# Softmax of four attention layers: ScalarE takes the exponential head by head from PSUM, with its row sum

**Profile.** One profiled execution on the slowest core, in us unless ns is written; L12 is line 12 of the kernel. 1 busy time (PEld: TensorE's weight loads), 2 busy tenths in 40 slices (PEclk: granted clock), 3 DMA queues, 4 the chain that ended last, 5 costly groups with the idle time before them and its releaser, 6 DMA issues.

```text
span 606.5 us, 6310 instructions
## 1 busy us (share of the span) xinstructions
PE 495.2 (82%) x2060; PEld 341.3 (56%) x2060; DVE 406.2 (67%) x939; ACT 230.8 (38%) x449; POOL 199.7 (33%) x133
## 2 busy tenths in 40 slices
PE   4867678789888999899898995885686678999894
PEld 3545455557666666555564662564554446677572
DVE  3989988977775454362555338787988976743454
ACT  3341554435534343364342432443442345302102
POOL 3215633353432325224242224552143334400001
PEclk9986999979997999899997998997987979899998
DMA  8900000000000000000003000000000000000000
GB/s 324 400 4 0 1 1 1 0 1 1 2 0 1 0 2 0 0 1 18 1 1 138 1 0 1 1 0 2 1 1 0 0 1 1 1 0 1 0 2 35
DMA packets 3055, 14.27 MB, mean 24 GB/s; under 512 B 720, under 2 KB 1104, under 8 KB 2640
## 3 DMA queue, kind: packets, MB, share of 16 engines
q1 hardware_dynamic: 2016, 12.97, 5.4%
q10 hardware_dynamic: 1008, 0.91, 0.5%
HBM read 13.35 MB, written 0.52 MB: 23 GB/s over the span
## 4 chain that ended last, share of the span: by engine, by line
PE 53%; DVE 27%; ACT 10%; issue 6%; POOL 2%; DMA 1%; POOLq 0%; SPq 0%; DVEq 0%; ACTq 0%
PE TB L1362 9%; PE SC L1236 7%; PE MB L1265 5%; DVE mx L954 4%; PE SC L1337 4%; PE SC L1336 4%; PE SC L1335 4%; DVE probs L960 4%; ACT probs L691 3%; PE TB L1252 3%; PE SC L1399 2%; PE SC L1401 2%; PE SC L1400 2%; ACT PT L702 2%; DVE PT L1100 2%
## 5 line engine op out<-in xcount | busy, mean ns | idle before, releaser
L572 POOL TENSOR_TENSOR probs<-probs,rden 128x1232 f32<-128x1232 f32 x32 | 72.3, 2258 | 163.1 <-DVE rden L974 163.1
L1100 DVE SCALAR_TENSOR_TENSOR PT<-SC,col,PT 128x512 f32<-128x512 f32 x64 | 48.0, 749 | 80.7 <-ACT PT L748 61.6
L1236 PE MATMUL SC<-Kp,xnT 128*128 128x385 f32 (+1 forms) x192 | 92.8, 595 | 6.3 <-ACT xnT L685 2.9
L1252 PE MATMUL TB<-sqw,probs 128*128 128x128 f32 x320 | 50.6, 293 | 47.5 <-ACT PT L702 34.8
L691 ACT ACTIVATE probs<-probs 128x770 f32<-128x770 f32 x64 | 42.2, 710 | 99.7 <-DVE probs L960 99.7
L1362 PE MATMUL TB<-PT,w 128*128 128x512 f32 x128 | 69.0, 621 | 10.6 <-DVE PT L1100 10.6
L1265 PE MATMUL MB<-PT,Vp 128*128 128x256 f32 (+1 forms) x320 | 74.8, 391 | 0.0
L1335 PE MATMUL SC<-x_part,w_hi 128*128 128x512 f32 x128 | 73.8, 576 | 0.0
L1252 PEld LDWEIGHTS TB<-sqw,probs 128*128 128x128 f32 x320 | 37.2, 145 | 64.1 <-ACT PT L702 42.4
L748 ACT ACTIVATE PT<-SC,col 128x512 f32<-128x512 f32 x64 | 43.9, 687 | 74.8 <-PE SC L1337 74.8
L1265 PEld LDWEIGHTS MB<-PT,Vp 128*128 128x128 f32 (+1 forms) x320 | 63.4, 199 | 14.4 <-issue 6.0
(11 more groups left out here) (186 smaller groups left out, 768.1 us busy)
## 6 DMA issues: line engine op xcount, KB each, us to landing
w<-w_in SPq DMA_DIRECT2D x1, 4096.0 KB, 15.1
kv<-kv_in SPq DMA_DIRECT2D x4, 512.0 KB, 8.1
w<-w_in SPq DMA_DIRECT2D x1, 2048.0 KB, 19.6
kv<-w_in SPq DMA_DIRECT2D x1, 2048.0 KB, 7.6
sqw<-sqw_in SPq DMA_DIRECT2D x1, 808.0 KB, 12.4
x<-x_in SPq DMA_DIRECT2D x1, 512.0 KB, 3.8
out<-x SPq DMA_DIRECT2D x2, 256.0 KB, 2.0
row<-row_in ACTq DMA_DIRECT2D x1, 378.5 KB, 6.8
```

The costliest lines, as they stand in the source:

```text
L572: pool.tensor_tensor(pv, pv, rden[:, k % 3, :].rearrange("p (h a) -> p h a", a=1) .broadcast_to([P, H, SK]), ALU.mult).then_inc(probs_read ...
L1100: dve.scalar_tensor_tensor(out=gg[:, j % 2, :], in0=SC[2 * (j % 2)][:, :], scalar=col[:, bass.ds(e * 2 * FT + (COL["b1"][0] + j), 1)], in1 ...
L1236: ins = pe.matmul(dst, q, Kp[l % 2][:, u * B // U, SK * h0:SK * h1], start=True, stop=not masked)
L1252: ins = pe.transpose(TB[n % 2][0:m, P * (c - c0):P * (c - c0) + P], probs[:, k % 3, k0:k0 + m], ident)
```

**Starting point.**

- measured, median of 3: 607.95 us
- profiled execution, span: 606.5 us
- TensorE matmul busy: 495.2 us (82%)
- VectorE busy: 406.2 us (67%)
- ScalarE busy: 230.8 us (38%)
- GpSimd busy: 199.7 us (33%)
- VectorE busy from 50 to 80 us, all attention: 28.26 of 30 us
- VectorE busy from 230 to 260 us, all experts: 13.74 of 30 us
- the chain that ended last, by engine: PE 53%, DVE 27%, ACT 10%, issue 6%
- transposes of one tile and their copies, undisturbed: begun at 125.85 us, last copy over at 128.05 us

**Task.**

```python
q = (xn @ w_q).reshape(B, SQ, NUM_HEADS, DIM_HEAD)
scores = jnp.einsum('bqhd,bkhd->bhqk', q * SCALE, k)
attn = jax.nn.softmax(scores, axis=-1)
out = jnp.einsum('bhqk,bkhd->bqhd', attn, v).reshape(B, SQ, INNER)
...
x = x + jnp.tanh(g_xattn[0]) * _L0_xattn_ref(...)   # and so on: attention, feed-forward, four times
```

**Change tried.** VectorE still takes the maxima of the three banks, then writes their negatives to a small new tensor `nmx`. ScalarE runs one exponential for each head, straight from PSUM to `probs`, with the head's column of `nmx` as bias; `accum_out` sums its row into `den`. The subtraction and the two row sums on VectorE go. A score bank is now given back by ScalarE after the last exponential that reads it.

```diff
+        nmx = sb("nmx", [P, 3, H])
...
# scalar, item X
-                    for c, (k0, k1) in enumerate(HALVES):
-                        act.wait_ge(scores_taken, 3 * k + 2 + c)
-                        act.activation(probs[:, k % 3, k0:k1], probs[:, k % 3, k0:k1],
-                                       ACT.Exp).then_inc(exp_ready, 1)
+                    r = k % 3
+                    act.wait_ge(max_ready, k + 1)
+                    if k >= 3:
+                        act.wait_ge(pt_full, 3 * (k - 2))
+                    for c, (h0, h1) in enumerate(HEADS):
+                        for h in range(h0, h1):
+                            ins = act.activation(probs[:, r, SK * h:SK * h + SK],
+                                                 bank(item[1:], c)[:, SK * (h - h0):SK * (h - h0) + SK], ACT.Exp,
+                                                 bias=nmx[:, r, h:h + 1], accum_out=den[:, r, h:h + 1])
+                        ins.then_inc(scores_taken, 1)
...
# vector, item S
-                        dve.wait_ge(pt_full, 3 * (k - 2))
-                    for c, (h0, h1) in enumerate(HEADS):
-                        dve.tensor_tensor(
...
-                            ALU.subtract).then_inc(scores_taken, 1)
+                        dve.wait_ge(scores_taken, 3 * (k - 2))
+                    dve.tensor_scalar(nmx[:, r, :], mx[:, r, :], -1.0, None, ALU.mult).then_inc(max_ready, 1)
...
# vector, item N
-                    for c, (k0, k1) in enumerate(HALVES):
-                        dve.wait_ge(exp_ready, 2 * k + 1 + c)
-                        ins = dve.tensor_reduce(den[:, r, k0 // SK:k1 // SK],
-                                                probs[:, r, k0:k1].rearrange("p (h k) -> p h k", k=SK),
-                                                AX.X, ALU.add)
-                    link(ins)
+                    dve.wait_ge(scores_taken, 3 * (k + 1))
                     dve.reciprocal(rden[:, r, :], den[:, r, :]).then_inc(rden_ready, 1)
```

More of the change, by code:

```diff
@@ L29 @@
 HEADS = [(0, 5), (5, 10), (10, 16)]
-HALVES = [(0, SK * HEADS[1][1]), (SK * HEADS[1][1], HK)]
 CH = [(c, min(P, HK - c)) for c in range(0, HK, P)]
@@ L436, in build @@
         scores_taken = sem("scores_taken")
-        exp_ready = sem("exp_ready")
+        max_ready = sem("max_ready")
         rden_ready = sem("rden_ready")
@@ L957, in _ @@
                     if k >= 3:
-                        dve.wait_ge(pt_full, 3 * (k - 2))
-                    for c, (h0, h1) in enumerate(HEADS):
-                        dve.tensor_tensor(
-                            probs[:, r, SK * h0:SK * h1].rearrange("p (h k) -> p h k", k=SK),
-                            bank(item[1:], c)[:, 0:SK * (h1 - h0)].rearrange("p (h k) -> p h k", k=SK),
-                            mx[:, r, h0:h1].rearrange("p (h a) -> p h a", a=1).broadcast_to([P, h1 - h0, SK]),
-                            ALU.subtract).then_inc(scores_taken, 1)
+                        dve.wait_ge(scores_taken, 3 * (k - 2))
+                    dve.tensor_scalar(nmx[:, r, :], mx[:, r, :], -1.0, None, ALU.mult).then_inc(max_ready, 1)
                 elif kind == "N":
```

**Estimate beforehand.** Bound: a tile's handoffs in a row, closing through ScalarE, 12 us where 10.7 stood. 1 to 1.5 us more on about 28 tiles gave some 37 us more, so 645 us, 80% range 612 to 685.

**Effect.** Run time went up by 16.4%.

The changed kernel takes 710.13 us (701.29 to 711.16), the kernel before 607.84 us in the same comparison: a ratio of 1.164, 95% interval 1.156 to 1.173. That is 102 us slower; the forecast was 645 us with a range up to 685. The profile after is of the execution of 701.29 us, so it shows 93 of these 102 us (spans 606.5 and 699.5).

What follows compares the result with a forecast made beforehand.

Steps and rivals of the forecast that it cites:

- VectorE's lost work: Subtraction and sums leave VectorE, about 3.1 us a tile; shortens the path only where VectorE is last to finish.
- The size of the exponentials: A tile's exponentials on ScalarE: estimated 5 to 7 us in all, growing ScalarE by about 4 to 5 us.
- 318 ns for one head with bias: One head's exponential on ScalarE: some 237 ns for 77 columns plus 81 for bias; 5.1 us a tile without overlap.
- The loop: Attention: exponentials, inverse, GpSimd's multiplication, transposes with copies, other ScalarE items, next exponentials; 12 us a tile where 10.7 stood.
- Small exponentials that overlap with a nearly free row sum: Rival on ScalarE: about 3.7 us a tile, VectorE's 3.1 us off the path in half the tiles, near 580 us; faster 0.13.

**Why the direction was right and the size was wrong.**

The main cause: the exponentials of a tile grew from 1.32 us to 5.01 us on ScalarE, and the whole of that went onto the path. With the waits and the VectorE work of the changed kernel, but three exponentials a tile without bias and row sum (1.32 us), the kernel took 582.1 us; with sixteen and their row sums (5.01 us) it took 710.1 us. That is 128 us for 32 tiles, 4.0 us a tile, for 3.7 us more of exponentials.

- VectorE's lost work shortens the path only where VectorE is the last to finish: right, but the forecast counted nothing for it. In the run of 582.1 us VectorE lost the subtractions and sums, 98 us busy, while ScalarE's exponentials stayed as long as before, and the time fell by 27.6 us. The 128 us less these 28 are the 100 us of the whole change; that is the same runs taken in two steps and proves nothing more.
- The size of the exponentials, which the prediction put at 5 to 7 us a tile with 6 in the sum: too high by one microsecond, and not the error. The trace has 5.01 us. Its 318 ns for one head with bias lies at the low end of the single rows (317 to 447 ns with the row sums put back on VectorE), but they overlap: sixteen took 3.55 us, 0.22 us each. The read of the row sum added 0.09 us a head.
- The Trainium skill, page "ScalarE: Activation LUTs", section "What ACT_TABLE_LOAD costs", gives about 280 ns + 0.833 ns an element for an ACTIVATE with a bias column and an overlap of some 93 ns; as an estimate that is 344 - 93 = 251 ns a head, 4.0 us a tile. The trace has less, 0.22 us a head and 3.55 us a tile.
- The loop was the step that failed. The prediction ran it from the exponentials through the inverse, GpSimd's multiplication and the transposes with their copies to the next exponentials. It made this 12 us with exponentials of 6 us, against 10.7 us of one tile before, and so charged 1 to 1.5 us a tile. With the 1.3 us of before the same sum is 7.3 us: it gave the exponentials 3.4 us of slack, and most of their growth was to be hidden. The runs show no such slack. 3.7 us more of exponentials cost 4.0 us a tile, and the tiles took 10.0 to 10.1 us before and 12.9 to 13.4 us after.
- That loop was not the binding one. In the chain of the changed kernel GpSimd has 1%, and of the 81.1 us that TensorE stood before transposes, 74.0 were for ScalarE's copies and 7.1 for the multiplication. In 14 of the 31 steps from tile to tile the order even puts the next exponentials ahead of the tile's own copies. The path runs along the in-order engines instead: exponentials, then ScalarE's copies of the tile before, the transposes and next scores behind them on TensorE, the next transposes and copies, the next exponentials; and in the steps between through a neighbour's projection and VectorE's update, norm and maxima. The exponentials stand in it with 22% of 699.5 us, 153 us, against 3.4% of 606.5 us, 21 us, before.
- The length is paid in two ways. Unused copies of about 3.4 us a tile, put on ScalarE in the kernel before as ballast, cost 68 us when they stood behind the exponentials, and 123 us when they stood ahead of them. The second holds up VectorE too, which waits for the exponentials at the sums (125 us where 12.5 were) with its later items behind. The changed kernel has this wait at its inverse, 163.7 us. Had the prediction's loop been the binding one, the ballast behind would have been nearly free, since it ran during the tile's own sums, inverse and multiplication.
- That the score banks come back later, after ScalarE instead of VectorE, is not needed for the loss. With the banks given back by VectorE as before and only the exponentials long, the kernel took 730.8 us. A share of it is not excluded: TensorE waited 16.2 us for banks that exponentials held in the changed kernel.
- Small exponentials that overlap with a nearly free row sum, at 3.7 us a tile, were to the prediction the way to a faster kernel, 580 us. Without the row sum they took 3.55 us, but with the sums back on VectorE that kernel still took 669.1 us. The 582 us came only at 1.32 us a tile.

Open is how much of the loss is TensorE's own: for nearly the same count of matmuls in the first attention stretch it was busy 139.8 us in place of 126.8, at a mean granted clock of 0.82 in place of 0.89. It stood idle longer in between, 74 us of this stretch in place of 34. In the chain TensorE has 44% of 699.5 us, 308 us, after the change and 53% of 606.5 us, 321 us, before, so the chain gives no sign that its longer busy time made the loss. That was not tried apart; nor is it shown why 3.7 us more of exponentials cost 4.0 us a tile and not 3.7.

**What to carry to other kernels.**

Moving work from a busier engine to a less busy one by busy share says little when neither is full: first follow the chain through the in-order queues, and ask which items stand behind the grown one on each engine. One operation over several heads pays its fixed part once; a bias or a row sum for each head makes it one operation for each head. The same 1232 columns took 1.32 us in two or three pieces, 3.55 us in sixteen with a bias, and 5.01 us in sixteen with a bias and a row sum. A bound for such a move is cheap to get: shorten the grown operation alone, with the same waits, and the difference is its price (128 us here), and what the short form saves against the kernel before is the gain (28 us).

**What the runs showed of the hardware that was not expected.**

An exponential with a row sum is two instructions in the profile, the ACTIVATE and an ACTIVATION_READ_ACCUMULATOR; the pair started every 0.30 us with the scores in PSUM and every 0.343 us with 77 columns in SBUF, where the read began 0.25 us after its exponential and not 0.20.

The negation of 128x16 maxima took 0.17 us in 24 of the 32 tiles and 0.52 to 1.54 us in eight. In all eight GpSimd was at work when it began, and it ended within 0.04 us of GpSimd's instruction (here 170.77 + 2.26 = 173.03 us; 171.61 + 1.46 = 173.07 us):

```profile
170.77 2.26 POOL L583 TENSOR_TENSOR Kp<-kvs,col 128x1232 f32<-128x1232 f32 x1
171.61 1.46 DVE L965 TENSOR_SCALAR nmx<-mx 128x16 f32<-128x16 f32 x1
```

The Trainium skill, page "SBUF — State Buffer", section "Who interferes with whom", has VectorE and GpSimd share a pair of ports that one of them holds for a whole instruction, and names `tensor_scalar` among the operations that can want it. The trace agrees in these eight places. The 32 negations took 12.6 us in all, and they are in the run of 582 us too (14.9 us), so this is no part of the difference between 582 and 710 us.
